# Graph network on one core: in the last aggregation, GpSimd subtracts the counts of every other tile

## What was changed

For each odd tile of the aggregation with attention, GpSimd does the subtraction of the two gathered tables in place, in its own program order right after it has started the gather of index n + 7 (the last one after the last gather). VectorE does the subtraction of the even tiles only, and for odd tiles waits for GpSimd's. An unused semaphore name gives way to one for GpSimd's subtractions.

```diff
--- before.py
+++ after.py
@@ -1489,7 +1489,13 @@
 
             with ExitStack() as ph:
                 cin = dma_sems(*[f"counts_in{k}" for k in range(R)])
-                diff, own_ready, mm_done, e_ready, least, in_degree = fresh(ph, "diff", "own_ready", "mm_done", "e_ready", "least", "in_degree")
+                diff, own_ready, mm_done, e_ready, least, diff_pool = fresh(ph, "diff", "own_ready", "mm_done", "e_ready", "least", "diff_pool")
+                def subtract(pool, n):
+                    if n < 5:
+                        pool.wait_ge(cin[n], 16)
+                    pool.wait_ge(cin[(n + 5) % R], 16 * ((n + 5) // R + 1))
+                    nc.gpsimd.tensor_tensor(counts[n % R], counts[(n + 5) % R], counts[n % R], ALU.subtract).then_inc(diff_pool, 1)
+
                 with nc.Block() as block:
                     @block.gpsimd
                     def _(pool):
@@ -1498,6 +1504,11 @@
                             at = NT + v if v < 5 else v - 5
                             nc.gpsimd.indirect_dma_start(out=counts[v % R], out_offset=None, in_=snap_tab,
                                                          in_offset=bass.IndirectOffsetOnAxis(ap=own_at[:, at:at + 1], axis=0)).then_inc(cin[v % R], 16)
+                            n = v - 7
+                            if attention and n % 2 == 1 and n > 0:
+                                subtract(pool, n)
+                        if attention and NT - 2 > (NT + 4) - 7:
+                            subtract(pool, NT - 2)
 
                     @block.vector
                     def _(dve):
@@ -1515,9 +1526,13 @@
                                 dve.wait_ge(cin[n], 16)
                             dve.wait_ge(cin[(n + 5) % R], 16 * ((n + 5) // R + 1))
                             if attention:
-                                nc.vector.tensor_tensor(own, upto, own, ALU.subtract).then_inc(diff, 1)
+                                if n % 2 == 0:
+                                    nc.vector.tensor_tensor(own, upto, own, ALU.subtract).then_inc(diff, 1)
                                 dve.wait_ge(e_ready, n + 1)
-                                dve.wait_ge(diff, n + 1)
+                                if n % 2 == 0:
+                                    dve.wait_ge(diff, n // 2 + 1)
+                                else:
+                                    dve.wait_ge(diff_pool, n // 2 + 1)
                                 nc.vector.scalar_tensor_tensor(own, e_buf[n % 2], 3e38, own, ALU.min, ALU.mult).then_inc(own_ready, 1)
                             else:
                                 nc.vector.scalar_tensor_tensor(own, upto, 1.0, own, ALU.mult, ALU.subtract, accum_out=edges_of[:, n:n + 1]).then_inc(diff, 1)
```

## What the kernel has to compute

```python
h = x @ W.T + b
node_s1 = h @ a1
node_s2 = h @ a2
z = node_s1[src] + node_s2[dst]
edge_e = jnp.exp(-jax.nn.leaky_relu(z, ALPHA))
msgs = edge_e[:, None] * h[dst]
h_prime = jax.ops.segment_sum(msgs, src, num_segments=n)
mu = jnp.mean(h_prime, axis=-1, keepdims=True)
var = jnp.mean(jnp.square(h_prime - mu), axis=-1, keepdims=True)
h_norm = (h_prime - mu) * jax.lax.rsqrt(var + LN_EPS) * ln_w + ln_b
return jax.nn.elu(h_norm)
```

## Where the time went without the edit

| what | value |
|---|---|
| measured, median of three | 7686.38 us |
| the profiled execution's own time | 7678.19 us |
| its span | 7676.5 us |
| VectorE busy | 4171.7 us (54%) |
| GpSimd busy | 4143.9 us (54%) |
| TensorE matmuls busy | 3413.6 us (44%) |
| ScalarE busy | 1504.6 us (20%) |
| last aggregation, first subtraction to end of the last product | 7329.31 to 7587.40 us of the span |

### Profiler output for the unedited kernel

One profiled execution on the slowest core, in us unless ns is written; L12 is line 12 of the kernel. 1 busy time (PEld: TensorE's weight loads), 2 busy tenths in 40 slices (PEclk: granted clock), 3 DMA queues, 4 the chain that ended last, 5 costly groups with the idle time before them and its releaser, 6 DMA issues. The chain is left out here.

```text
span 7676.5 us, 52760 instructions
## 1 busy us (share of the span) xinstructions
PE 3413.6 (44%) x13794; PEld 2148.8 (28%) x13796; DVE 4171.7 (54%) x5389; ACT 1504.6 (20%) x3071; POOL 4143.9 (54%) x4239
## 2 busy tenths in 40 slices
PE   4456555563656556564323333323333323333354
PEld 2245444452545444432101111111111101111221
DVE  4556565565666556554444544434455344455488
ACT  0111111111111111100222222222222222222221
POOL 0456555543555555411766665676665576666221
PEclk7666666675666666677555555655555555565577
DMA  0455555534555555353322332222232222233142
GB/s 21 141 152 160 151 159 151 150 91 131 156 152 155 153 150 153 108 193 118 96 80 91 99 94 84 84 85 92 89 96 93 80 86 88 91 97 92 44 192 77
DMA packets 539815, 878.22 MB, mean 114 GB/s; under 512 B 85125, under 2 KB 382577, under 8 KB 531358
## 3 DMA queue, kind: packets, MB, share of 16 engines
q0 software_dynamic: 167968, 479.61, 21.4%
q1 hardware_dynamic: 371576, 395.35, 16.3%
HBM read 553.95 MB, written 320.67 MB: 114 GB/s over the span
## 5 line engine op out<-in xcount | busy, mean ns | idle before, releaser
L1241 POOL DMA_INDIRECT big<-h_tab,big x2352 | 2247.9, 956 | 1157.0 <-issue 832.0
L635 POOL DMA_INDIRECT big<-kv_tab,big x1664 | 1629.6, 979 | 1155.2 <-DVE big L814 710.1
L1281 PE MATMUL psum<-big 128*128 128x512 f32 x1176 | 1049.0, 1045 | 2244.1 <-ACT big L1264 1145.6
L1307 DVE TENSOR_TENSOR psum<-psum,big 128x1024 f32<-128x1024 f32 x294 | 553.0, 1881 | 1766.4 <-remote 866.8
L1281 PEld LDWEIGHTS psum<-big 128*128 128x128 f32 x1176 | 329.4, 309 | 2804.4 <-issue 1532.3
L1258 ACT COPY big<-big 128x1024 f32<-128x1024 f32 x294 | 564.2, 1919 | 2499.4 <-DVE big L1301 1876.9
L720 PE MATMUL psum<-big 128*128 128x128 bf16 x1408 | 568.6, 404 | 939.0 <-ACT big L674 461.2
L764 PE MATMUL psum<-big 128*128 128x136 f32 x3328 | 791.8, 398 | 183.4 <-DVE big L845 102.4
L674 ACT COPY big<-psum 125x128 f32<-125x128 f32 x1408 | 375.8, 267 | 2111.5 <-remote 1113.0
L764 PEld LDWEIGHTS psum<-big 128*128 128x128 f32 x3328 | 683.0, 287 | 243.1 <-issue 199.0
L809 DVE TENSOR_TENSOR big<-psum,big 128x512 f32<-128x512 f32 x416 | 286.8, 689 | 765.6 <-remote 597.2
(11 more groups left out here) (389 smaller groups left out, 3333.8 us busy)
## 6 DMA issues: line engine op xcount, KB each, us to landing
run_tab<-big SPq DMA_DIRECT2D x294, 512.0 KB
snap_tab<-big SPq DMA_DIRECT2D x176, 448.0 KB
item_tab<-big SPq DMA_DIRECT2D x208, 272.0 KB
big<-loc_tab SPq DMA_DIRECT2D x104, 512.0 KB
big<-h_tab,big POOLq DMA_INDIRECT x2352
big<-kv_tab,big POOLq DMA_INDIRECT x1664
snap_tab<-big SPq DMA_DIRECT2D x176, 52.0 KB
kv_tab<-big SPq DMA_DIRECT2D x10, 640.0 KB
```

The source lines that it names most:

```text
L635: nc.gpsimd.indirect_dma_start(out=kv[:, b % SLOTS, k, :], out_offset=None, in_=kv_tab, in_offset=bass.IndirectOffsetOnAxis(ap=src_item[:, ...
L1241: nc.gpsimd.indirect_dma_start(out=got[j % RING][:, k * D:(k + 1) * D], out_offset=None, in_=h_tab, in_offset=bass.IndirectOffsetOnAxis(ap ...
L1281: ins_ = nc.tensor.matmul(bank[2 * (j % DEEP) + k][:, :], ea_T[j % DEEP], w_blocks[:, k * 512:(k + 1) * 512], start=True, stop=True)
L1307: nc.vector.tensor_tensor(by_feature(msg[j % DEEP]), by_feature(msg[j % DEEP]), got[j % RING].rearrange("p (t f) -> p f t", f=D), ALU.add) ...
```

## Forecast, written ahead of the run

VectorE was taken to bound the last aggregation: per two tiles, 17.6 us of VectorE plus 7.3 us of excluded GpSimd make 24.9 instead of 21.1 us. Twelve pairs add 46 us, giving 7732 us, range 7700 to 7755.

## Measured

Change in run time: +0.5%.

| | before | after |
|---|---|---|
| measured, median of ten | 7691.79 us | 7730.44 us |
| lowest to highest | 7676.07 to 7706.73 us | 7715.92 to 7746.04 us |
| span of the profiled execution | 7676.5 us | 7743.8 us |
| last aggregation, first subtraction to end of the last product | 258.1 us | 298.8 us |

The ratio is 1.005, with a 95% interval of 1.0038 to 1.0063: the kernel became slower by about 39 us. The aggregation itself grew by 40.7 us (7356.06 to 7654.83 us of the new span). The profiled spans differ by 67 us; of that, 26.8 us already lie ahead of the aggregation, which starts at 7356.06 instead of 7329.31 us, where the two programs do the same. So the stretch is a better witness than the two spans.

What follows compares the result with a forecast made beforehand.

Steps and rivals of the forecast that it cites:

- mutual exclusion: Last aggregation: a GpSimd subtraction reading two SBUF tiles excludes VectorE both ways for its whole length; +46 us, slower 0.82.
- VectorE bounds the stage: Last aggregation: three VectorE operations per tile, 21.1 us for two tiles; 42 us ceiling of gain if engines ran together.
- The gather as evidence: GpSimd gather at 7471.55 us took 3.74 us instead of 0.96, so GpSimd stood still until VectorE let go.
- The subtraction's size: GpSimd's subtraction of 3200 columns in the last aggregation takes 7.3 us, the middle of 5.8 and 8.8 us.
- How the loss appears: Last aggregation: two tiles cost five VectorE operations, 17.6 us, plus GpSimd's 7.3 us: 24.9 instead of 21.1 us.
- The rival: Last aggregation: GpSimd's reads slip between VectorE's, and a 19.1 us chain per two tiles binds; 7662 us; faster 0.07.

## Afterwards

### Why the prediction was right, and where its sizes were off

The kernel took 7730.44 us against 7691.79 before, +0.50% (interval 0.38 to 0.63%). The prediction was 7732 us, slower, by mutual exclusion of the two engines. That the two times lie 2 us apart is in part luck: the prediction added 46 us to 7686 us, and what came was 39 us on 7692 us.

**The main cause.** GpSimd's subtraction of two SBUF tiles and VectorE's operations on two SBUF tiles do not run at the same time. Each odd tile takes a 3.5 us operation off VectorE and puts a 6.8 us standstill in its place. Three runs show it; their traces come from a later session than the one before, and VectorE's undisturbed operations take the same time in both. With the subtraction moved ahead of the gather, VectorE waited for no result of GpSimd any more, and yet the aggregation took 293.0 us against 258.1 before and 298.8 with the change; twelve of VectorE's operations took 9.6 to 10.2 us instead of 3.5. With VectorE keeping all its work and GpSimd doing 22 subtractions of a third of the width that nobody needed, 21 of them during the aggregation, it took 302.3 us. With GpSimd filling the tile instead, which reads nothing, it took 215.3 us. So what costs is neither the place of the subtraction nor GpSimd's work as such, but that GpSimd reads while VectorE runs these operations, which all have two SBUF inputs. The Trainium skill, page "SBUF — State Buffer", section "Who interferes with whom", states this pair of cases: a VectorE instruction with two SBUF inputs contends with a GpSimd instruction that reads SBUF, not with one that only writes it. The runs agree with both halves (10.10 us instead of 3.55; 2.78 us of filling inside an unstretched 3.49).

**VectorE bounds the stage: right.** Three operations of 3.5 us per tile ran without a pause, and with twelve of them gone and nothing in their place the stretch fell by 42.8 us, where the prediction had a ceiling of 42.

**The gather as evidence: right.** The trace before had a gather of 3.74 us, ending 0.81 us after the VectorE operation beside it, where others take 0.96 us. That showed only the one direction, GpSimd stopped by VectorE, and for a gather. That a subtraction is stopped alike and that GpSimd stops VectorE as well was an inference, and it held: a product of VectorE that began while GpSimd subtracted took 10.01 us and ended 3.34 us after it.

**The subtraction's size: the term that missed.** The prediction took 7.3 us, the middle of 5.8 to 8.8 us, from a write of 3200 columns in 2.92 us. Measured from VectorE's release to GpSimd's end it is 6.8 us. So a pair of tiles cost 24.66 us in nearly all of the ten pairs in which VectorE waited, not 24.9, and the twelve pairs together 40.7 us, not 46. The record of the instruction says 9.6 us, since it contains 2.8 us of standing behind VectorE: whoever had summed busy times would have added too much. The Trainium skill, page "GPSIMD Engine Reference", section "Elementwise — side-by-side cycle accounting", has 4497 ns for an addition of 2048 f32 columns; scaled to 3200 that is 7.0 us as an estimate, and the measured 6.8 us is near it.

**How the loss appears: not as put.** The prediction spoke of an exclusion and added five VectorE operations to one of GpSimd. In ten of the twelve odd tiles VectorE was not stopped in an operation but idle, 6.95 us each, for the result: the subtraction got in just when VectorE had only the product left that needs it. In the first and the last odd tile it was stopped inside an operation. A waiting pair costs 24.66 us and one with VectorE stopped inside an operation 24.10 us in the run with the early subtraction: the late place costs about 0.5 us for each of the ten, 5 to 6 us of the 40.7, and the exclusion the other 35, net of the 42 us of work that VectorE gave up.

**The rival.** The other side, 7662 us, wanted GpSimd's reads to slip between VectorE's. None of GpSimd's 45 subtractions during the aggregation, in the changed kernel and the two kernels with early or with extra subtractions, shows that. The 3200 columns end 6.77 to 6.83 us after VectorE's operation beside them, and the 1066 columns 2.29 to 2.32 us, but for one that was not held; and each of the 35 VectorE operations still under way at GpSimd's end goes on for 3.34 or 3.35 us, almost its whole length.

### What to carry to other kernels

Before two-input work is moved from a busy VectorE to an idle GpSimd, look in the trace for a GpSimd instruction beside a two-input VectorE one. If it is stretched and ends a fixed time after VectorE's, suspect that they exclude each other; such a row shows only that VectorE holds GpSimd, and a run with unneeded GpSimd reads beside VectorE, as here, shows the other direction. Under exclusion the move pays only if GpSimd is faster at the work than VectorE, which it was not here (6.8 against 3.5 us). Moving the work earlier won back only 5.8 of the 40.7 us, since the time is then lost inside VectorE's own operations, where no list of waits shows it; compare the mean and the longest duration of VectorE's lines. Work that GpSimd only writes, such as a fill, did run for free beside VectorE.

### What the runs showed of the hardware that was not expected

An operation of VectorE held up by GpSimd ends 3.35 us after the release, where the same operation otherwise takes 3.49 to 3.55 us. VectorE so loses about 0.25 us less than GpSimd's own time: 10.10 - 3.55 = 6.55 us against 6.8 us at 3200 columns, and 5.61 - 3.55 = 2.06 us against 2.3 us at 1066 columns.

The order in which the records start does not always tell who stands still. In the kernel with the extra subtractions of a third of the width, one of them starts 0.38 us behind VectorE's product and still runs its free 2.44 us, while the product takes 6.17 us; before this product VectorE had been idle for 0.48 us. What decides who goes first in such a case stays open:

```profile
7371.55 6.17 DVE L1524 SCALAR_TENSOR_TENSOR big<-big 128x3200 f32<-128x3200 f32 x1 [0.48 <-DVE big L1521]
7371.93 2.44 POOL L1503 TENSOR_TENSOR big<-big 128x1066 f32<-128x1066 f32 x1
```

Whether an operation of VectorE with only one SBUF input would have gone on beside GpSimd's subtraction was not tried. For a gather the trace of the kernel before has the case, in an earlier stage: beside a VectorE operation with one input in SBUF and one in PSUM it takes 0.95 us and ends inside it, while the gather of 3.74 us beside a VectorE operation with two SBUF inputs ends 0.81 us behind it:

```profile
4510.06 2.27 DVE L1301 TENSOR_TENSOR_SCAN big<-big,psum 128x1024 f32<-128x1024 bf16 x1
4510.18 0.95 POOL L1241 DMA_INDIRECT big<-h_tab,big  x1 [0.31 <-issue]
```
